# Self-attention of a decoder: one constant product per step in place of two, from step 24 on

## The edit

Steps before 24 issue what they did. From step 24 on, a step that issued two constant products issues one: 41 matmuls fewer in a round, 82 of the 212 in all. Nothing that is read changes.

```diff
-FILL, FILL_FROM = 2, 8
+FILL, FILL_FROM, FILL_LESS = 2, 8, 24
@@ stage A, end of a PE step
                             if i % 8 == 7 and i >= 23:
                                 pe.wait_ge(rs["a_otc"], i // 8 - 1)
-                            for _ in range(FILL):
+                            for _ in range(FILL if i < FILL_LESS else 1):
                                 mm(bank[6][:], ident_b, causal_b, start=True, stop=True)
```

## The program it belongs to

```python
qkv = jnp.einsum('bsm,qhdm->qbhsd', x, W_qkv)
Q, K, V = (qkv[0], qkv[1], qkv[2])
scores = jnp.einsum('bhqd,bhkd->bhqk', Q, K)
causal_mask = jnp.triu(jnp.ones((S, S), dtype=bool), k=1)
scores = jnp.where(causal_mask, NEG_INF, scores) * scale
attn = jax.nn.softmax(scores, axis=-1)
ctx = jnp.einsum('bhqk,bhkd->bhqd', attn, V)
return jnp.einsum('bsf,df->bsd', concat, W_o)
```

## Baseline

| what | value |
|---|---|
| time, median of 3 runs | 1474.92 us (1470.57 to 1475.48) |
| the profiled execution's own time, and its span | 1477.75 us, 1476.0 us |
| PE busy | 1273.0 us (86%) |
| VectorE (DVE) busy | 1007.2 us (68%) |
| ScalarE (ACT) busy | 777.8 us (53%) |
| GpSimd (POOL) busy | 596.8 us (40%) |
| mean granted clock of PE | 0.953 |
| matmuls of L776, both rounds | 212 |

### Its profile

One profiled execution on the slowest core, in us unless ns is written; L12 is line 12 of the kernel. 1 busy time (PEld: TensorE's weight loads), 2 busy tenths in 40 slices (PEclk: granted clock), 3 DMA queues, 4 the chain that ended last, 5 costly groups with the idle time before them and its releaser, 6 DMA issues.

```text
span 1476.0 us, 22289 instructions
## 1 busy us (share of the span) xinstructions
PE 1273.0 (86%) x6827; PEld 765.8 (52%) x6827; DVE 1007.2 (68%) x2587; ACT 777.8 (53%) x1537; POOL 596.8 (40%) x1007
## 2 busy tenths in 40 slices
PE   8899999997776577999888989999977665889997
PEld 3344566543334355777633445664433343657775
DVE  6676544557776768888765765445577766688887
ACT  1555344336776455656525553443277764656664
POOL 4223211117786453444522242010177864434443
PEclk8999999999999799999988999999999997999999
DMA  6000000000000011111100000000000000111111
GB/s 255 1 1 1 1 1 1 1 1 1 2 2 1 15 58 43 44 44 43 46 29 1 2 1 1 1 1 1 1 1 1 2 1 22 57 37 44 44 44 43
DMA packets 18152, 32.93 MB, mean 22 GB/s; under 512 B 1726, under 2 KB 6386, under 8 KB 17906
## 3 DMA queue, kind: packets, MB, share of 16 engines
q1 hardware_dynamic: 18034, 31.51, 6.9%
HBM read 30.45 MB, written 1.05 MB: 21 GB/s over the span
## 4 chain that ended last, share of the span: by engine, by line
PE 59%; DVE 13%; issue 12%; POOL 12%; ACT 4%; POOLq 0%; DVEq 0%; ACTq 0%
POOL shared_acf L1646 6%; PE low_banks L802 4%; PE low_banks L929 4%; PE bank L776 3%; PE low_banks L931 3%; PE low_banks L930 3%; PE low_banks L853 2%; PE bank L763 2%; PE bank L862 2%; PE low_banks L849 2%; PE low_banks L789 2%; PE low_banks L723 2%; PE bank L622 2%; PE bank L824 2%; PE low_banks L919 2%
## 5 line engine op out<-in xcount | busy, mean ns | idle before, releaser
L1680 POOL TENSOR_SCALAR hidden_r<-shared_bd 128x512 fp32r<-128x512 f32 x256 | 184.2, 721 | 224.9 <-ACT shared_bd L1141 222.2
L1519 DVE TENSOR_TENSOR hidden_r<-shared_bd,hidden_r 128x512 fp32r<-128x512 f32 x256 | 187.7, 747 | 54.5 <-POOL hidden_r L1680 54.4
L1646 POOL TENSOR_SCALAR shared_acf<-shared_acf,drin 128x512 bf16<-128x512 f32 x256 | 182.7, 714 | 87.0 <-DVE drin L1494 68.2
L1127 ACT ACTIVATE shared_acf<-shared_bd 128x512 f32<-128x512 int8 x256 | 160.1, 627 | 94.9 <-POOL shared_acf L1646 88.5
L885 PE MATMUL low_banks<-cb,shared_acf 128*128 128x128 bf16 x1024 | 108.8, 235 | 95.5 <-DVE shared_bd L1486 53.4
L1141 ACT ACTIVATE shared_bd<-low_banks,small 128x512 f32<-128x512 f32 x172 | 118.5, 689 | 127.7 <-DVE hidden_r L1519 101.0
L885 PEld LDWEIGHTS low_banks<-cb,shared_acf 128*128 128x128 bf16 x1024 | 75.4, 105 | 166.7 <-POOL shared_acf L1646 87.4
L929 PE MATMUL low_banks<-hidden_r,weights_r 128*128 128x512 f32 x256 | 108.9, 425 | 35.0 <-DVE shared_acf L1532 18.9
L1416 DVE CUSTOM_DVE_ANT_0 low_banks<-low_banks,cb 128x128 f32<-128x128 f32 (+3 forms) x256 | 119.0, 519 | 25.1 <-PE low_banks L723 24.9
L1486 DVE COPY shared_bd<-low_banks 128x512 bf16<-128x512 bf16 x256 | 105.5, 415 | 30.2 <-PE low_banks L885 28.9
L931 PE MATMUL low_banks<-hidden_r,weights_r 128*128 128x512 f32 x256 | 101.6, 397 | 0.0
(11 more groups left out here) (262 smaller groups left out, 3103.4 us busy)
## 6 DMA issues: line engine op xcount, KB each, us to landing
w1F<-in_f_w SPq DMA_DIRECT2D x40, 256.0 KB, 2.7
w2F<-in_f_w SPq DMA_DIRECT2D x40, 256.0 KB, 2.7
X<-in_x SPq DMA_DIRECT2D x4, 256.0 KB, 3.3
wBk<-in_b_wk SPq DMA_DIRECT2D x1, 1024.0 KB, 8.5
out<-shared_acf SPq DMA_DIRECT2D x4, 256.0 KB, 3.3
cf<-in_const_f SPq DMA_DIRECT2D x1, 968.0 KB, 11.9
cb<-in_const_b SPq DMA_DIRECT2D x1, 864.0 KB, 13.9
small<-in_w_small SPq DMA_DIRECT2D x1, 709.0 KB
```

The costliest lines, as they stand in the source:

```text
L1127: av(Ed[:, j % 4, :], y8[:, j % 4, :], ACT.Exp, scale=1.0 / GRID, accum_out=dsum[:, j % 4:j % 4 + 1]).then_inc(rs["d_exp"], 1)
L1519: v.tensor_tensor(hl[:, j % 3, :], hid1[:, j % 2, :], hh[:, j % 3, :], ALU.subtract) \
L1646: g.tensor_scalar(Pb[:, j % 4, :], Ed[:, j % 4, :], drin[:, j % 4:j % 4 + 1], 8.0, ALU.mult, ALU.add).then_inc(rs["d_p4"], 1)
L1680: g.tensor_scalar(hh[:, i % 3, :], hid1[:, i % 2, :], 1.0, 1.0, ALU.mult, ALU.mult).then_inc(rs["f_hi"], 1)
```

## Timing with the edit

Change in run time: +1.4%.

| | before | one product from step 24 on |
|---|---|---|
| time, median | 1473.82 us (4 runs, 1470.57 to 1475.48) | 1496.24 us (4 runs, 1487.84 to 1498.18) |
| ratio, 95% interval | | 1.0144 [1.0101, 1.0187] |
| profiled execution, and its span | 1477.75 us, 1476.0 us | 1498.18 us, 1496.5 us |
| mean granted clock | 0.953 | 0.926 |
| PE busy, matmuls | 1273.0 us, 6827 | 1292.8 us, 6745 |

The kernel became 22.4 us slower. PE does 82 matmuls less and is busy for 19.8 us more, while DVE and ACT work as long as before: the matmuls that are left last longer.

A forecast was written before the change was run, and what follows sets the result against it. PE was taken to bound stage A from step 24 on. Removed products span 17 us over both rounds; half, about 8 us, was to come off, giving 1468 us, range 1459 to 1485 us.

The forecast's parts named there:

- What bounds the stage: Stage A from step 24: PE itself bounds it, busy 20.00 of 20 us; constant products hold 16.7 us of the chain.
- the step that the forecast looked at: Stage A step where DVE's maximum was said to end at 95.47 us and the next scores load at 95.58.
- the same wait: Scores load at 95.58 us behind DVE's maximum: PE would only arrive earlier there, so not all the gain comes off.
- The gain: Stage A, 41 steps a round: 8.6 us a round, 17 us over both; half taken, about 8 us.
- the clock's term: Stage A: clock 1.00 also at 86% PE busy; the change takes that to some 78%, named as the risk.
- this way to a slower kernel: Emptier stage A steps let the clock fall a few times a round; 8 us gain becomes about 10 loss, 1485 us.
- some 20 us a round: Stage A time assumed at a clock that makes PE's steps half as long again, in the slower case.
- The rival that fell: Experiments' rival, steps 38 to 61: PE meets waits at other moments; 18 of 41 of the loss, about 10 us slower.

## Review

### Why the prediction was wrong

The main cause of the measured outcome: with one constant product in place of two, TensorE's clock is at its lower level for more of the self-attention, and there its matmuls take longer: a pair of 128x512 products went from 1.12 to 2.02 us. In the trace of the changed kernel the 95 matmuls of one group of eight steps took 20.51 us at a granted clock of 0.67 in the first round and 15.84 us at 1.00 in the second, with the same instructions, against 16.50 us before. Over the stage, 26.3 us came in that way, net of what the fewer products saved. With one product in the steps 24 to 37 and from 62 on, ten runs of one kernel went from 1473.8 us at a mean clock of 0.950 to 1494.4 us at 0.930.

**What bounds the stage.** The forecast said that PE bounds it and that the products hold 16.7% of the chain of waits. The shares were read rightly, but even half of what the removed products span was too much to take off. In the steps 38 to 45, where the products held 23.2% of the chain, taking half away moved its length from 13.10 to 13.09 us: the work of VectorE and ScalarE on the same steps made a second path of equal length. One time of the step that the forecast looked at was misread: the last instruction of VectorE's maximum begins at 95.47 us and takes 0.14 us, it doesn't end there. The score load at 95.58 had waited 0.42 us for it, so the reading that PE would only come earlier to the same wait holds.

**The gain.** The forecast priced a product at 0.21 us, 17 us in all, and took half, 8 us, for the waits that stay. The sign was right and the size too large: groups of eight steps at full clock sum up to 98.4 us a round with one product and 100.6 us with two, which is 4.6 us for both rounds, 27% of the 17 in place of half. A third product added to each step cost 10.5 us by the same groups (12.7 us by the medians). So the price of a product is not one number: the second still stood mostly in time in which PE would have waited, the third no longer.

**The clock.** This is the step that failed. The forecast of 1468 us is the gain alone: the clock's term stands in it at nothing, since the clock "is 1.00 through this stretch, also where PE is 86% busy", and a slower kernel was given a chance of 0.24. In the profiled execution it measured 30.9 us. The average over 20 us said little: PE was to become 78% busy (the sum gives 77), and at full clock it was 81% busy in the group quoted above (12.85 of 15.84 us), yet the same group ran at 0.67 in the other round. Shortly behind the product with the values there are stretches of 3 us in which PE was busy for only 1.7 to 2.4 us, and several of the falls in the traces follow on them; one begins ahead of the first step that the change touches. Such a stretch doesn't decide it alone, as the kernel before has it too (1.86 us) and kept its clock there. The two products did not rule falls out either: with one product in the steps 38 to 61 alone, the steps that still issue two show falls as well. What the runs show is that with fewer products at the step's end the clock is low for longer over the stage. Mean clocks of single runs were 0.946 to 0.959 with two, 0.926 to 0.938 with one, 0.910 to 0.913 with none; the traces have 0, 85 and 48 (two traces), and 130 us at the lower level in this stage. Three products held the clock no higher than two (0.946 to 0.953).

**The size of the loss.** The forecast named this way to a slower kernel and had its mechanism right, with too small a size: 18 us of loss against 8 of gain, 1485 us. Steps that are half as long again lose a third of each microsecond at the lower level, 0.33; the trace has 30.9 us lost in 85, which is 0.36, so that price was nearly right. By that price 18 us need some 55 us at the lower level (an estimate, 18 divided by 0.33), which is more than "some 20 us a round" unless these are counted at full clock; the trace had 85 (48 us in round 1 and 37 us in round 2, from the lengths of the groups and what their clocks lack to 1.00). The 30.9 us less the 4.6 us of gain and the 5.8 us by which the rest of the program came out shorter give the 20.5 us between the spans. The loss also isn't one number: a second comparison of the same two kernels gave 12.4 us (ratio 1.0088 [1.0057, 1.012]) where the first gave 22.4 (1.0144 [1.0101, 1.0187]).

**The rival that fell.** That fewer products cost by shifting PE against its waits, without the clock, would have made a kernel with one product in the steps 38 to 61 alone 10 us slower; it took 1.002 [0.9998, 1.0041] of the time before, and groups of eight steps with one product at full clock are never longer than with two. What stays open is the condition under which the clock falls. With as many products as before, but one of the two moved between two score products that had run side by side, the kernel took 1503.28 us, three of four runs had mean clocks of 0.931 to 0.938, and the clock was low for 51 us of the stage. So the number of products isn't all that counts; that edit also made the steps longer, so it doesn't say whether place or length did it.

### What to carry to other kernels

A product whose result nobody reads can pay for itself: judge it by the granted clock as well as by the time that it takes, and don't take a high busy share over many steps for a sign that the clock will hold. Before a gain is counted from a share of the chain of waits, ask what path stands beside it; here 23.2% of a chain hid a second path that was 0.01 us shorter. Where falls come by chance, compare the time of several runs with their clocks, and compare the same stretch of instructions at both clocks.

### What the runs showed that was not expected

- PE's busy time rose from 1273.0 to 1292.8 us as 82 matmuls were taken away. The Trainium skill, "Perfetto Trace Analysis", section "Identifying the Most-Contended Engine", warns that matmul busy time is no good measure of how near PE is to its peak; these numbers agree.
- Scores on different 32 partitions that stand next to each other in the queue start 0.01 us apart. One full-width product put between them parts them by 0.75 us, and costs 1.1 to 1.4 us for each group of eight steps that has both kinds of scores, at a clock of 1.00, though the number of products is the same.
- Groups of steps at full clock repeat to 0.02 us between executions in most cases, while the whole kernel before scatters between 1469.01 and 1480.15 us, at mean clocks from 0.959 to 0.948.
